# One part of an expert's weights split later on VectorE, and constant products of TensorE moved from the end of the attention into the prologue

### Which function is being tuned?

```python
x = x + attention(layernorm(x))            # 16 heads, local softmax (window 128) minus/plus random features
x = x + mlstm(layernorm(x), ctx, ctx)      # 4 heads, gated by a scan over the tokens
x = x + experts(layernorm(x))              # 8 experts, 256 -> 1024 -> 256, sigmoid gates over 0.5
```

### Which lines change?

Three things change. In the last chunk, VectorE's low part of piece 1 of expert 0 moves from behind its factors of step 5 to behind step 8, between two mLSTM products; ScalarE's high part stays. Nine constant products are added ahead of the transpose of the keys' maximum (`mkT`) and eight ahead of the transposes of the first chunk's key features (`kfT`, 0), and in both places TensorE now takes the bank, and runs the constant products, before it waits for the data. The eight constant products ahead of the last pair's transposes (`pT`, 3, 7) are gone.

```diff
-FILLERS = {("x1T", 0): 5, ("s", 1, 0): 6, ("sg", 0, 0): 5, ("s", 2, 0): 8, ("sg", 1, 0): 6, ("sg", 2, 0): 6, ("pT", 1, 1): 6, ("pT", NT - 1, HP - 3): 8, ("pT", NT - 1, HP - 1): 8,
+FILLERS = {("x1T", 0): 5, ("mkT",): 9, ("kfT", 0): 8, ("s", 1, 0): 6, ("sg", 0, 0): 5, ("s", 2, 0): 8, ("sg", 1, 0): 6, ("sg", 2, 0): 6, ("pT", 1, 1): 6, ("pT", NT - 1, HP - 3): 8,
...
-                    if last and s in (2, 5):
-                        weights_low(0, s // 3)
+                    if last and s == 2:
+                        weights_low(0, 0)
...
             for s in LAST_STEPS:
                 for name in LAST_STEPS[s]:
                     late(name)
+                if s == HP:
+                    weights_low(0, 1)
...
                 if w == 0:
                     pe.wait_ge(qf_ready, c + 1)
-                elif c == 0:
-                    pe.wait_ge(kf0_ready, 1)
-                else:
+                elif c:
                     pe.wait_ge(kf_ready, c)
                 dst = begin(name, c)
+                if (w, c) == (1, 0):
+                    pe.wait_ge(kf0_ready, 1)
...
             scores(0, 0)
+            mk_dst = begin("mkT")
             pe.wait_ge(mk_ready, 1)
-            end(nc.tensor.transpose(begin("mkT")[0:H, 0:P], mk1[:, :], ident[:, :]), "mkT")
+            end(nc.tensor.transpose(mk_dst[0:H, 0:P], mk1[:, :], ident[:, :]), "mkT")
```

### Where does the old version spend its time?

How to read it: one execution, slowest core, us unless ns; L and a number is a source line. 1 busy time by engine, 2 the same in 40 slices (tenths; PEclk the granted TensorE clock), 3 DMA queues, 4 the chain that set the end, 5 groups by cost and what they waited for, 6 DMA issues and landing times.

```text
span 381.5 us, 6456 instructions; the slowest of 8 cores (378.1 to 381.6 us)
## 1 busy us (share of the span) xinstructions
PE 354.1 (93%) x2367; PEld 301.9 (79%) x2367; DVE 227.9 (60%) x498; ACT 206.8 (54%) x455; POOL 95.2 (25%) x134
## 2 busy tenths in 40 slices
PE   6998778899898799989999999999999999999995
PEld 4576566776766688778999999889898898889894
DVE  5597986676876916974457337652646536465423
ACT  4544677665744434128344557765656556466341
POOL 8422743362734536643312000000000000000000
PEclk9996999999999969998999999999999999999999
DMA  6357697545873201212300003342331413300001
GB/s 140 65 137 167 150 207 136 133 104 128 223 156 96 82 15 56 75 37 60 108 2 1 2 0 112 112 138 84 110 110 41 135 48 110 112 1 2 1 2 55
DMA packets 29665, 32.88 MB, mean 86 GB/s; under 512 B 7369, under 2 KB 25745, under 8 KB 29634
## 3 DMA queue, kind: packets, MB, share of 16 engines
q1 hardware_dynamic: 28800, 31.42, 31.8%
q10 hardware_dynamic: 834, 1.05, 1.1%
HBM read 26.24 MB, written 4.85 MB: 81 GB/s over the span
## 4 chain that ended last, share of the span: by engine, by line
PE 70%; DVE 14%; ACT 7%; POOL 4%; issue 3%; POOLq 0%; DVEq 0%
PE bankA L1818 10%; PE bankB L1838 7%; PE bankC L1818 7%; PE bankC L1838 6%; PE bankB L1818 6%; PE bankE L1838 5%; PE bankD L1838 5%; PE bankC L1619 3%; ACT E L865 2%; PE bankE L1584 2%; PE bankD L1630 2%; PE bankD L1729 2%; PE bankB L1542 1%; PE bankA L1714 1%; POOL E L780 1%
## 5 line engine op out<-in xcount | busy, mean ns | idle before, releaser
L1492 DVE TENSOR_TENSOR hidr<-kf,hidr 128x512 fp32r<-128x512 f32 x64 | 44.6, 696 | 88.3 <-ACT kf L1046 88.2
L780 POOL TENSOR_TENSOR E<-E,GP 128x512 f32<-128x512 f32 (+1 forms) x32 | 37.4, 1172 | 47.4 <-DVE GP L1201 47.0
L1818 PE MATMUL bankA<-qkhl,split 128*128 128x512 f32 (+1 forms) x192 | 44.0, 367 | 0.0
L1044 ACT ACTIVATE hidr<-bankA,b1p 128x512 fp32r<-128x512 f32 (+1 forms) x32 | 20.3, 635 | 37.3 <-PE bankA L1818 37.3
L1818 PEld LDWEIGHTS bankA<-qkhl,split 128*128 128x128 f32 x192 | 31.3, 189 | 4.9 <-issue 0.3
L1838 PEld LDWEIGHTS bankB<-split,hidr 128*128 128x128 f32 x240 | 32.0, 189 | 3.4 <-DVE hidr L1492 1.4
L1838 PE MATMUL bankB<-split,hidr 128*128 128x256 f32 x240 | 33.9, 282 | 0.7 <-DVE hidr L1492 0.7
L1838 PE MATMUL bankC<-split,hidr 128*128 128x256 f32 x240 | 33.9, 282 | 0.0
L1016 ACT ACTIVATE GP<-bankC 128x512 f32<-128x512 f32 (+1 forms) x32 | 17.5, 546 | 25.1 <-PE bankC L1619 24.7
L1838 PEld LDWEIGHTS bankC<-split,hidr 128*128 128x128 f32 x240 | 31.0, 191 | 0.1
L1818 PE MATMUL bankC<-qkhl,split 128*128 128x256 f32 (+1 forms) x144 | 29.7, 351 | 0.0
(11 more groups left out here) (324 smaller groups left out, 736.1 us busy)
## 6 DMA issues: line engine op xcount, KB each, us to landing
wraw<-in_w SPq DMA_DIRECT2D x16, 512.0 KB, 4.1
qk_tm<-in_w SPq DMA_DIRECT2D x8, 512.0 KB, 3.6
wqkv_sb<-in_w SPq DMA_DIRECT2D x8, 512.0 KB, 4.0
f_dram<-split SPq DMA_DIRECT2D x14, 192.0 KB, 3.1
split<-f_dram SPq DMA_DIRECT2D x14, 192.0 KB
split<-qk_dram SPq DMA_DIRECT2D x12, 128.0 KB, 3.3
split<-f_dram SPq DMA_DIRECT2D x14, 96.0 KB
qk_dram<-qkhl_late SPq DMA_DIRECT2D x2, 512.0 KB, 7.3
```

Source lines behind the costliest of these rows:

```text
L780: nc.gpsimd.tensor_tensor(e, e, GW[:, u % 2, :, 0:slots(c), :], ALU.add).then_inc(p_ready, 1)
L1044: nc.scalar.activation(hidr[:, n % RING, 0, i * w:(i + 1) * w], bank("up", n)[:, i * w:(i + 1) * w], ACT.Relu, bias=b1p[:, e, k:k + 1])
L1492: nc.vector.tensor_tensor(hidr[:, n % RING, 1, :], hid[:, n % RING, :], hidr[:, n % RING, 0, :].bitcast(F32), ALU.subtract).then_inc(hid_s ...
L1818: ins = nc.tensor.matmul(dst[:, o:o + chunks * P], w1p[e % 2][w][:, c, k * P:(k + 1) * P], x3[s][:, c, tokens], start=m == 0, stop=m == le ...
```

### How fast was the old version?

| what | before |
| --- | --- |
| time, median of 3 runs | 383.38 us (383.23 to 383.76) |
| time of the profiled execution | 383.45 us |
| its span, slowest core (core 4) | 381.6 us |
| spans of the eight cores | 378.1 to 381.6 us |
| TensorE busy | 354.1 us (93%) |
| VectorE busy | 227.9 us (60%) |
| ScalarE busy | 206.8 us (54%) |
| GpSimd busy | 95.2 us (25%) |
| mean granted clock of TensorE, core 4 | 0.978 |

### Did it help?

New time over old: 0.9907, so faster.

| what | before | after |
| --- | --- | --- |
| time, median | 383.31 us (383.12 to 383.76, 4 runs) | 380.23 us (378.87 to 381.25, 4 runs) |
| time of the profiled execution | 383.45 us | 381.25 us |
| its span, slowest core | 381.6 us (core 4) | 379.2 us (core 5) |
| mean of the eight cores' spans | 380.4 us | 376.1 us |

The changed kernel is faster: ratio 0.9907, interval 0.9883 to 0.9931. The profiled execution is the slowest of the changed kernel's four. In it, the slowest core gained 2.4 us against the slowest before, and the cores on average 4.3 us: their spans now lie 5.8 us apart, where they lay 3.5 us apart.

A forecast was written before the change was run, and what follows sets the result against it. The prediction took the attention's end as bound by a chain through VectorE, GpSimd and TensorE, then by TensorE at half its clock. Its sum was 383.4 - 3.2 (this stage) - 0.5 (prologue) = 379.7 us, range 377.6 to 382.0.

The forecast's parts named there:

- Moving the low part: End of the attention: VectorE's low part moved into its idle time takes 0.7 to 1.2 us from TensorE's wait, without cost.
- Dropping the constant products: End of the attention: eight constant products fewer ahead of the last transposes, counted as 1.5 to 2.5 us gained.
- if the clock stays up other products gain 1 to 1.5: End of the attention: shorter idle time keeps the clock up, other products gain 1 to 1.5 us; chance one in two.
- this stage gains 2.5 to 4.5 us: End of the attention, whole: gain of 2.5 to 4.5 us, of which 3.2 us were taken.
- What the sum took off for further waits: End of the attention: only 3.2 of 2.5 to 4.5 us taken, since products behind it also run into waits.
- The prologue's constant products keep the clock up there: Prologue: nine constant products fill TensorE's 0.80 us idle time; if the clock stays up, VectorE's 0.59 us wait goes, counted 0.5.
- The strongest way to end slower: Prologue and end of the attention: clock falls in both, new products run at half clock, stage gain lost; about 385 us.

### Why was the prediction right and where it was not?

The main cause of the measured gain is the end of the attention, and in it TensorE's clock. Constant products are matmuls of constants whose result is overwritten; the low part is VectorE's subtraction of 1.22 us that splits a weight. From the constant products of the last chunk's pair 5 of heads to VectorE's first work on the context of that chunk, six of eight cores took 15.7 us before, and seven took 10.5 after. I call this stretch the stage. Three terms make up its 5.2 us, each measured:

- **The clock, 2.8 us.** Before, TensorE stood 1.74 us for GpSimd's sum, and the granted clock then fell to 0.50 (1.2 in place of 2.4 GHz), on core 4 from 133.2 to 140.0 us. With eight more constant products in that wait, which left 0.39 us of it, and nothing else changed, the clock stayed at 1.00 there on all eight cores and the stretch took 12.9 us; the kernel ran at 0.9932 of its time (0.9911 to 0.9953), though it did more work. Over all seven kernels, the clock fell there on 23 of 24 cores where TensorE waited 1.74 us, on 9 of 24 where it waited 0.90, and on none of 8 where it waited 0.39. The Trainium skill says in "TensorE: Matmul & The Clock Gate", section "A second HAM failure mode: psum-queue depth-cycling", that frequent short idle times between groups of matmuls make the clock go back and forth between its two levels; this trace agrees in kind, but there was one idle time of 1.74 us among transposes and narrow products, and one fall.
- **The dropped constant products, 1.3 us at full clock.** Without them but with the low part in its old place, the one core whose clock held took 11.6 us, 1.3 less than 12.9.
- **The moved low part, 1.1 us.** 11.6 to 10.5. The other order gives nearly the same: with the low part moved and the products kept, the five cores whose clock held took 11.9 us, 1.0 less than 12.9 and 1.4 more than 10.5. GpSimd's sum took 1.27 us in place of 2.11, and VectorE's next factors came a low part earlier. "SBUF — State Buffer" of the Trainium skill, section "Who interferes with whom", has it that a VectorE instruction with two inputs in SBUF contends with a GpSimd instruction that reads SBUF. The trace agrees: the sum took 2.11 to 2.13 us wherever the low part ran beside it, and 1.26 to 1.27 where it had moved. In the low part's new place it agrees again: two selects of GpSimd there took 1.79 us together, where one by itself takes 0.41.

The two edits of the end also add up in time, within wide intervals: the moved low part alone brought the kernel to 0.9949 of its time, the dropped products alone to 0.9932, both to 0.9871.

Step by step, of a forecast of 379.7 us against 380.23 measured:

- *Moving the low part takes 0.7 to 1.2 us from TensorE's wait, and costs nothing in its new place.* The gain was 1.0 to 1.1 us; TensorE's wait itself went from 1.74 to 0.90 us. The new place isn't free: the low part holds up GpSimd's selects by about 1 us, and VectorE's next product then waits 0.38 us for them. What of this reaches the end of the stretch isn't measured by itself; it is inside the 1.0 to 1.1.
- *Dropping the constant products brings 1.5 to 2.5 us; if the clock stays up other products gain 1 to 1.5; one chance in two. With the low part, this stage gains 2.5 to 4.5 us, and 3.2 go into the sum.* This is the term that was sized too small: the stage gave 5.2 us on most cores. The eight products took 2.91 us at half the clock and 1.66 at full. So 1.25 of the clock's 2.8 us is theirs, and with the 1.3 of dropping them at full clock that makes 2.55; the other products gained the remaining 1.55. Each part came at the top of what was counted for it. What the sum took off for further waits wasn't lost, and the clock held on seven of eight cores of the changed kernel. It held on five of eight with the low part moved alone, and on three of eight with both edits of the end alone, so a chance of one half was no bad figure.
- *The prologue's constant products keep the clock up there and bring 0.5 us.* The step failed, though its mechanism came true. The clock stayed at 1.00 from 30 to 38 us and the keys' maximum came 0.5 us sooner on the median core, counted from the first scores. But it then fell at other places, between 38 and 63 us, and VectorE stood 1.36 us for the values' products on core 4, where it had stood 0.41. The median core then began the stretch at the end of the attention 0.6 us later than before, counted from the first scores. The prologue part alone left the time where it was: ratio 0.9996 (0.9978 to 1.0014).
- *The strongest way to end slower: the clock falls in both places all the same, the new products run at half the clock, and without the dropped ones the clock stays low.* It did not come. The new products ran at full clock, and without the dropped ones, with the long wait still there, the stretch shortened by 1.3 to 1.6 us even where the clock stayed low as long as before.

So the time came near the forecast by luck, because errors cancelled: the stage gave 2.0 us more than the 3.2 in the sum, and the slowest core kept little of that. Time is the slowest of eight cores. In the changed kernel's profiled execution that was core 5. It gained 5.2 us in the stage and 0.6 behind it, and had lost 3.6 ahead of it: 0.8 by a later start of the first scores, which no edit made, and the rest between them and the stage, where its clock was at half from 42.3 to 49.1 and again from 55.9 to 62.7 us. Core 0, whose clock held from the prologue to the end, ended at 373.4 us. The cores gained 4.3 us on average and the slowest 2.4 in that execution; in the median of four it was 3.1, against 3.7 in the sum.

The forecast also left out a fall of the clock in the mLSTM, between about 169 and 178 us, that the change doesn't touch. It costs a core about 1.5 us, five of eight cores had it before and five after, and in both kernels the slowest core was among them.

What stays open is what brings the falls between 50 and 65 us. They came on single cores with the old prologue too: on two with both edits of the end alone, on one with the dropped products alone, and on one with only the wait filled. That one had a second fall from 98.7 to 105.6 us, and its span was 381.5 us beside 378.0 to 379.1 on the seven others. How much of the slowest core's loss belongs to the new prologue isn't settled by these runs. Nor is it what decides, at a wait of 0.90 us, whether a core's clock falls.

### What carries over to other kernels?

A wait of TensorE among transposes and narrow products can cost more behind it than in itself, here 2.8 us behind one of 1.74: read the granted clock of the stretch after each such wait, and price the wait with it. Constant products are worth their time only where TensorE would stand otherwise: in the wait eight of them cost nothing, as the transposes behind began at 132.41 us in place of 132.42, and ahead of the last transposes they cost 1.3 of their 1.66 us. And a gain that is the same on every core needs to be checked on the slowest one, because a clock that is held in one place may fall in the next.

### What did the runs show of the hardware?

A clock that was held at one place fell at another soon after: with the prologue's constant products alone it stayed at 1.00 from 30 to 38 us, and six of eight cores had their fall between 38 and 48 us instead. In the same code some cores had a fall and others not: with both edits of the end, five cores fell at 133 to 134 us and three did not, with the same work of TensorE behind the same wait of 0.90 us. "TensorE: Matmul & The Clock Gate" of the Trainium skill, section 'Part 1: The HAM clock gate (the "warmup" mystery)', says that the same kernel can run a different number of slow matmuls at its start from run to run; here eight cores of one execution differed in the middle of the kernel. The mean granted clock of the cores in the changed kernel was 0.977 to 1.000, and their spans 379.2 to 373.4 us.

The start of the first scores, ahead of all that was changed, lay between 25.98 and 28.63 us from core to core and run to run. Times inside the prologue have to be counted from an event of the same core, or they show up to 2.6 us that no edit made.
